# Leaving out the 50 idle products ahead of the transposes of z

## The diff under test

The stage `z_t` loses its 50 idle products; the order of all stages stays as it is.

```diff
-out.B.5 end_y ctx.5+1 node.5 n0_root z_t+50 end_apply inproj expert.0 end_x n0_stats xc n1_apply conv dt_fold.1 expert.1 silu.0 bc bcdt soft expert.2
+out.B.5 end_y ctx.5+1 node.5 n0_root z_t end_apply inproj expert.0 end_x n0_stats xc n1_apply conv dt_fold.1 expert.1 silu.0 bc bcdt soft expert.2
```

## What the kernel has to compute

```python
xn = _layernorm(x, axis=-1)
x = x + _L0_attn_ref(xn, ...) + _L0_ffn_ref(xn, ...)   # encoder block; cell of six attention nodes
xn = _layernorm(x, axis=-1)
x = x + _L1_attn_ref(xn, ...) + _L1_ffn_ref(xn, ...)   # Mamba block and FFN; mixture of 8 experts
...
# in _L0_ffn_ref
return _layernorm(nodes[NUM_NOD - 1], ln_g, ln_b)
# in _mamba, whose input is a further layer norm of xn
xi, z = jnp.split(x @ in_proj_w, 2, axis=-1)
xc = _silu(conv(xi, conv_w) + conv_b)
dt, Bm, Cm = jnp.split(xc @ x_proj_w, [DT_RANK, DT_RANK + D_STATE], axis=-1)
... # scan over the 256 tokens
```

## Where the time went without the edit

| what | before |
|---|---|
| time, median of 3 runs | 234.15 us (232.73 to 238.36) |
| profiled execution, its own time | 234.03 us |
| its span, slowest core (core 2) | 232.0 us |
| spans of the eight cores | 227.4 to 232.0 us |
| granted TensorE clock, core 2 | 0.941 of full speed |
| TensorE (PE) busy | 213.6 us, 92% |
| VectorE (DVE) busy | 115.4 us, 50% |
| ScalarE (ACT) busy | 119.1 us, 51% |
| GpSimd (POOL) busy | 50.4 us, 22% |
| idle products, all stages (line 625) | 62 + 10 + 2 in three tensors |
| share of TensorE in the chain that ended last | 81% |

### Its profile

The page is one execution under the profiler, slowest core; times in us unless marked ns, Lnnn a source line. Parts: engine busy times, 40 slices in busy tenths (PEclk is TensorE's granted clock), DMA queues, the critical chain, the costliest instruction groups (busy, mean ns, idle before and its releaser), DMA issues.

```text
span 232.0 us, 4359 instructions; the slowest of 8 cores (227.4 to 232.0 us)
## 1 busy us (share of the span) xinstructions
PE 213.6 (92%) x1668; PEld 153.5 (66%) x1668; DVE 115.4 (50%) x227; ACT 119.1 (51%) x211; POOL 50.4 (22%) x62
## 2 busy tenths in 40 slices
PE   7299999999999999899998999989895999999994
PEld 5298776867667666556565666658682676675994
DVE  1113822372664436525045148235338899997622
ACT  2024554356237552674825543710599699798050
POOL 6894000000500000000000020123003954960400
PEclk9659997999999999999999999988999579999999
DMA  6995901449637751000003000053000004001000
GB/s 105 286 333 180 134 3 20 46 88 174 59 82 189 214 191 62 0 3 0 3 0 48 0 0 3 1 157 118 0 0 0 4 0 136 0 0 48 0 3 23
DMA packets 25908, 15.73 MB, mean 68 GB/s; under 512 B 18288, under 2 KB 22272, under 8 KB 25888
## 3 DMA queue, kind: packets, MB, share of 16 engines
q1 hardware_dynamic: 25456, 15.12, 27.1%
q10 hardware_dynamic: 432, 0.33, 0.6%
HBM read 14.27 MB, written 1.18 MB: 67 GB/s over the span
## 4 chain that ended last, share of the span: by engine, by line
PE 81%; ACT 6%; DVE 5%; DMA 4%; issue 2%; ACTq 0%
PE strips L794 11%; PE strips L823 10%; PE attn_out L837 7%; PE ps L1042 5%; PE ps L810 5%; PE ps L986 5%; DMA ident_bf<-in_ident_bf 4%; PE strips L625 3%; DVE row_max_B L1370 3%; PE ps L1055 3%; PE attn_out L1055 3%; PE ps L729 3%; PE ps L861 2%; PE ps L740 2%; PE attn_out L843 1%
## 5 line engine op out<-in xcount | busy, mean ns | idle before, releaser
L1141 ACT ACTIVATE probs<-strips 128x1024 f32<-128x1024 f32 x32 | 32.0, 1022 | 21.3 <-PE strips L823 19.4
L1370 DVE TENSOR_REDUCE row_max_B<-strips 128x4 f32<-128x1024 f32 x24 | 28.9, 1222 | 23.8 <-PE strips L794 23.6
L823 PE MATMUL strips<-q_heads_b,k_heads_b 32*128 32x256 f32 x192 | 22.7, 399 | 0.2 <-DVE row_max_A L1370 0.2
L794 PE MATMUL strips<-k_heads_b,q_heads_b 32*128 32x256 f32 x192 | 21.1, 399 | 1.0 <-DVE row_max_B L1370 0.6
L1370 DVE TENSOR_REDUCE row_max_A<-strips 128x4 f32<-128x1024 f32 x8 | 9.7, 1223 | 17.4 <-PE strips L794 17.4
L823 PEld LDWEIGHTS strips<-q_heads_b,k_heads_b 32*128 32x128 f32 x192 | 14.7, 184 | 4.0 <-issue 1.7
L794 PEld LDWEIGHTS strips<-k_heads_b,q_heads_b 32*128 32x128 f32 x192 | 13.3, 184 | 5.7 <-issue 2.5
L1699 POOL TENSOR_TENSOR hb<-nt,wmk 128x1024 f32<-128x1024 f32 x5 | 11.7, 2353 | 23.1 <-DVE wmk L1494 16.6
L1657 POOL TENSOR_TENSOR rstd_wo<-veps_wo,half_neg 128x2 f32<-128x2 f32 x1 | 0.7, 727 | 72.0 <-DVE veps_wo L1339 72.0
L1133 ACT ACTIVATE q_heads_b<-ps,bias_q 64x256 f32<-64x256 f32 x24 | 11.2, 468 | 8.1 <-PE ps L810 7.7
L1516 DVE TENSOR_TENSOR_SCAN hb<-strips,hb 128x1024 f32<-128x1024 f32 x6 | 13.7, 2286 | 0.2 <-POOL hb L1699 0.2
(11 more groups left out here) (332 smaller groups left out, 431.6 us busy)
## 6 DMA issues: line engine op xcount, KB each, us to landing
pos<-t_scr SPq DMA_DIRECT2D x16, 192.0 KB
w_e<-in_w_e SPq DMA_DIRECT2D x8, 256.0 KB, 6.8
probs<-in_w_e SPq DMA_DIRECT2D x8, 256.0 KB, 4.5
pack_room<-in_b_pack SPq DMA_DIRECT2D x2, 640.0 KB, 12.0
hb<-in_b_pack SPq DMA_DIRECT2D x2, 640.0 KB, 14.2
work<-in_b_pack SPq DMA_DIRECT2D x1, 640.0 KB, 9.6
t_scr<-table_row SPq DMA_DIRECT2D x16, 32.0 KB, 3.1
w_f<-in_w_f SPq DMA_DIRECT2D x2, 256.0 KB, 4.5
```

The costliest lines, as they stand in the source:

```text
L794: mm = pe.matmul(o[:, (2 * h + qc) * L:(2 * h + qc + 1) * L], head_of(q_heads, kind, u, h, qc * P, P), head_of(k_heads, kind, u, h, 0, L), ...
L823: mm = pe.matmul(o[:, (2 * h + kc) * L:(2 * h + kc + 1) * L], head_of(k_heads, kind, u, h, kc * P, P), head_of(q_heads, kind, u, h, 0, L), ...
L1141: act.activation(heads.rearrange("p h a b -> p (h a b)"), strip_half(b, "score", kind, u), ACT.Exp).then_inc(s_exp, 1)
L1370: dve.tensor_reduce(out=top.rearrange("p q h -> p h q"), in_=strip_half(b, "max", kind, u).rearrange("p (h q t) -> p h q t", h=UNIT, q=HAL ...
```

## Expected

The prediction took TensorE's transposes, projection and convolution after z to lie on the path, slowed by a low clock. It summed 234.15 - 0.35 + 0.2 + 1.9 = 235.9 us, 8 times in 10 between 232.9 and 239.2 us.

## On the chip

The kernel now needs 1.1% more time.

Without the 50 products the kernel takes 236.06 us (median; 235.35 to 237.44), beside 234.07 us (232.73 to 238.36) before: 1.0113 times as long, 95% interval 1.0063 to 1.0163. It is slower by about 2 us by the medians, and by 1.5 to 3.8 us by that interval, so clear of the noise. In some executions of any of these kernels the cores of one die (four of the eight) run at a lower granted clock and some per cent longer; the one of 238.36 us counts as such, and the interval, and every time and mean span of a core from the experiments on, leave such executions and dies out. The profiled execution took 235.84 us, its slowest core (core 1) 234.0 us.

The account below looks back on a forecast made before the run.

Parts of the forecast that it names:

- The direct gain: At the transposes of z: without the 50 products ahead of them they no longer wait, 0.3 to 0.4 us saved.
- the clock would still be low when z arrived: After TensorE idles over 6 us: clock expected still at 1.2 GHz when transposes, input projection and convolution begin.
- The cost of that: Transposes, input projection and convolution at half clock: 0.2 us more for the transposes, 1.9 us for the rest.
- 2.4 us after the first product: Clock rise seen in the 50 products; the same delay from the input projection on was put at 1.2 us cost.
- the end of the convolution: Late case for the clock rise: only after the projection and the convolution are through, costing 2.4 us.
- The way to a time that is not slower: From 180 to 190 us: the low clock falls otherwise, 2 to 4 us come back, giving 232.5 us.
- The total: Whole kernel without the 50 products: predicted time 235.9 us.

## Afterwards

### Why the prediction was right, and where one of its sizes was off

The main cause of the 2 us is the clock: with TensorE left idle for 6.1 us while VectorE and GpSimd normalise, its granted clock is at 0.50 (1.2 GHz) when z arrives, on all eight cores, and the transposes, the input projection and the convolution run at half the clock. From the addition on the last node's output to the first product with w_dt that costs 2.43 us in the mean of the cores (13.05 to 15.48 us). The Trainium skill, page "TensorE: Matmul & The Clock Gate", section "What's actually happening", says that "the default state is throttled, and activity releases the throttle." This trace agrees, with 0.50 after the gap and 1.00 from 168 us, once products ran again.

That it is the clock, and not the amount of work on TensorE, was shown by one program on different cores. In the profiled execution with 13 idle products just ahead of z, the one core on which the clock rose as they ended took 12.89 us for this stretch, the seven others 15.06 to 15.68 us. With 38 products in place of 50, five cores took 12.89 to 12.91 us, and one on which the clock fell during the convolution 14.58 us. Thirteen products at the head of the gap won back nothing (15.21 to 15.71 us, 235.87 us in all). That TensorE's time there is on the path was shown by making the convolution twice at full clock, with the 50 products in place: 1.72 us more in the stretch. Not all of such a loss reaches the end: of the 1.72 us, 0.7 us were left in the mean span of a core (230.9 beside 230.2 us), and of the 2.43 us, 1.8 us (232.16 beside 230.35 us), because on most cores the part from the first multiplication of the scan to the end got shorter, with a higher granted clock in it.

Step by step:

- The direct gain, transposes that no longer wait behind the products, was put at 0.3 to 0.4 us. On the profiled core it is 13.22 - 12.90 = 0.32 us: with 38 products in place of 50, which end before z is there, the same core took 12.90 us. The size is right, its working was not: the end of the products (162.53 us) and the writing of z (161.92 us) lie 0.61 us apart, not 0.4. What was held up is the start of the transposes, 162.37 us, which on the cores without a wait comes 0.65 us after z's operation starts and here came 1.05 us after it. This gain exists only where the products themselves had run at the low clock; on four of eight cores they ended 0.65 us before the transposes could begin, and nothing was to be gained.
- That the clock would still be low when z arrived was right on every core.
- The cost of that, 1.9 us and 0.2 us for the transposes, was the step whose size was off: it is 2.63 us on the slowest core (15.53 against 12.90): 0.25 for the transposes, 0.48 for the projection, 1.68 for the convolution, 0.22 for what follows. I had taken the rise near the middle between 2.4 us after the first product and the end of the convolution. From the 0.62 in the window from 166 to 168 us I estimate that it comes at about 167.5 us, 4.8 us after the projection's first product and with the convolution through. The 2.4 us came from products before which the clock had fallen with TensorE at work; on the four cores of the kernel before where this was so, it rose 2.2 to 2.7 us after the first idle product (my estimates from the windows). After an idle gap 2.9 us of products brought no rise on seven of eight cores, so that delay could not be carried over. Why it differs stays open.
- The way to a time that is not slower, that the low clock behind (180 to 190 us) would fall otherwise, took place in small. Six cores of eight end 53.2 to 53.5 us after the scan's first multiplication, where before six took 54.1 or 54.2 us. From 178 to 182 us all eight were granted 0.66 to 1.00, where before seven were at 0.50 to 0.58; one of the six was at 1.00 up to 190 us. But that is 0.6 to 1.0 us, not 2 to 4, and it missed the two cores that needed 54.5 us, one of which was the slowest and sets the time.
- The total, 235.9 us against 236.06 us, is closer than its terms: the cost was sized 0.5 us too low, and the rest of the program, which I had left at zero, took 0.3 us less on the slowest core (-0.72 up to this stretch and +0.42 behind it). Of the 0.72 us, 0.46 come from a fall of the clock ahead of the stretch that, in the profiled execution of the kernel before, slowed the last products of the attention output on four cores; the change does not touch these. That these errors partly cancel is luck.

### What to carry to other kernels

Before idle products are taken out as waste, look at the granted clock in the gap and at what runs right behind it: here the price was nearly the TensorE work on the path between the end of the gap and the rise of the clock, once over. When they are kept, see how close to the end of the gap they reach: here, with 50 that reached it or nearly so, the clock was up when z came on all eight cores and stayed up; with 38 that ended 1 to 2 us earlier than z could be turned, on five of six; with 13 at the head of the gap on none, and with 13 at its end on one of eight. The slowest of eight cores sets the time, so judge such a change by the same stretch on all cores.

### What the runs showed that was not expected

- The low clock costs what is on the path, not what is busy. In this stretch it nearly doubles the convolution (1.73 to 3.41 us); from 178 to 190 us, where VectorE is busy almost throughout, a core at 0.50 from 182 to 190 us took 54.5 us from the scan's first multiplication to the end, and one at 1.00 took 53.3 us: 1.2 us for 8 us of low clock. In the kernel before, a core at 0.50 to 0.57 in all of that time took 55.5 us.
- The fall comes late and can hit work. With 38 products they ended at 158.2 us on one core; its clock was still full from 160 to 162 us and fell to a mean of 0.56 in the next 2 us, after the transposes and under the convolution. With 13 early products that ended at 157.8 us, the clock was 1.00 from 158 to 160 us and 0.71 from 160 to 162 us, just as z arrived.
- In the kernel before no long gap came ahead of the fall at about 155 us on the slowest core: TensorE had been busy 1.22 us of the 2 us from 150 us on and 1.87 of the next 2. The fall cost that core 0.46 us ahead of the stretch (1.44 in place of 0.98 us for the last products of the attention output). Why the clock fell there on some cores and not on others of the same program stays open.
